# Expert rows that carry their own scale, shift and probabilities, parts of 8, 48 and 8 tiles, and additions during the last part

## The chip, the cores and the metric

The kernel runs on one core of a Trainium2 chip. The metric is the device time of one execution in microseconds (us), as the median of several runs. A span is the time from the first to the last instruction of one profiled execution. TensorE multiplies matrices (PE in the profile, PEld for its weight loads), VectorE is DVE, ScalarE is ACT, GpSimd is POOL, and SyncE (SP) issues most transfers. A q behind an engine's name (PEldq, ACTq) is that engine's sequencer: address arithmetic, semaphores, register loads.

## The reference

The input is 4 x 2048 tokens of 256 numbers. Two layers of an attention-like mixer and a feed-forward part are applied, each behind a layer norm and with a residual addition. The change touches only the last part, a mixture of experts:

```python
xn = layernorm(x)                               # per token: xn = x * rstd + shift
probs = softmax(xn @ router_w.T)                # 8 experts
topk_w, sel = top_k(probs, 2)                   # the weights are not renormalised
combine = (one_hot(sel, 8) * topk_w[..., None]).sum(axis=1)
h = einsum('td,eid->tei', xn, w1)               # gate and up, 512 each
y = h[..., 512:] * silu(h[..., :512])
x = x + einsum('tei,ehi,te->th', y, w2, combine)
```

## The kernel before

All is float32. Tokens lie in 64 tiles of 128 (one token per partition), and the residual `x` stays in SBUF as `[128, 64, 256]` through all stages. The stages run one after the other: load, attention, a feed-forward stage in quantised weights, a state-space stage, and `moe_stage`, each in one or more Blocks. A Block ends with a barrier over all engines.

`moe_stage` first routes: for each token it finds the two experts, and by prefix sums the place of each of its two copies in a list sorted by expert. The list is cut into slots of 128 rows, all of one expert; `te[n]` is the expert of slot n. Since the counts are only known on the chip, the number of slots is the largest that can be needed. The 64 tiles are cut into three parts (`PART_TILES`: 16, 32 and 16 tiles), each with its own list in HBM, `rows_in[part]`, and its own results, `rows_out[part]`. A part of t tiles has 2t+8 slots: 40, 72 and 40, together 152.

Block A: VectorE normalises the tiles of part 0 into a ring of four (`normalise_rows`, L2083), and GpSimd scatters each tile twice by indirect DMA to `rows_in` (`scatter_rows`, L2090): 32 DMAs for 16 tiles.

Block B is the loop over slots, written once and unrolled by four by `run_slots`. Each engine runs its own list of stages; a stage with lag k handles slot s-k in step s. In a step s, in program order:

- TensorE: `hidden(s)` (L2207: 8 passes of 512 columns), `turn_y(s-1)` (L2216: 4 transposes), `turn(s+1)` (L2198: 2 transposes of the loaded rows), `down(s-2)` (L2224: 8 passes of 256 columns). `hidden` and `down` each first read the expert of their slot from `te` into a register (`value_load`, L2202 and L2220).
- ScalarE: `silu(s)` (L2240), `take_xT(s+1)` (L2235: copies the transposed rows out of PSUM; `hidden(s+1)` waits for it), `take_out(s-2)` (L2245: copies the result out of PSUM).
- VectorE: `multiply(s)` (L2255), `take_yT(s-1)` (L2260).
- SyncE: `load(s+4)` (L2159), `store(s-2)` (L2163). All loads of a part wait until GpSimd says it is `placed`.
- GpSimd: normalises and scatters the tiles of parts 1 and 2 (96 DMAs), then, once all stores of part 0 have landed, fetches both rows of each tile of part 0 (`fetch_rows`, L2099), multiplies each by its weight (L2148) and adds it to `x` (L2151); then the same for part 1. It also issues the output of four tiles at a time (L2110).

Block C: GpSimd fetches the rows of the last 16 tiles (32 DMAs) in a ring of four tiles, VectorE multiplies and adds them (L2276), SyncE sends them out.

## Time and profile before

| | us |
|---|---|
| median of 3 runs (3464.24 to 3478.53) | 3477.01 |
| the profiled execution, its own time | 3470.67 |
| its span | 3468.9 |
| TensorE busy | 2880.2 (83%) |
| Block B, from the first load's issue to the last result copy | 2526.4 to 3419.0 |
| Block C to the end of the span | 3421.3 to 3468.9 |

Busy time is the sum over an engine's instructions. TensorE's matmuls are pipelined, so that a busy TensorE is one without gaps rather than one at its peak. The idle time of an engine that is not the bottleneck costs nothing.

### The profile page before, as it was taken

Reading aid. Unit: us, or ns where it says so; the run is one execution under the profiler, and the core shown is the slowest. Engines: PE = TensorE matmul, PEld = TensorE weight load, DVE = VectorE, ACT = ScalarE, POOL = GpSimd, SP = SyncE. Lnnn points to the kernel's source line nnn. Section 1 sums busy time; section 2 is a strip of 40 time slices with the busy share of each in tenths; the row PEclk is TensorE's granted clock in tenths of the full one; section 3 lists DMA queues with packets and bytes.
Section 4 is the critical chain, followed back from the end, with each engine's and each line's share of the span. In section 5 each row is a group of like instructions: output and inputs, shape, how many; then the busy total and the mean of one; then the engine's idle time right before and its main releaser. Section 6 shows DMA issues by size and latency. Waiting matters only on the chain. (4 is left out here: it accounts for less than half of the span.)

```text
span 3468.9 us, 51778 instructions
## 1 busy us (share of the span) xinstructions
PE 2880.2 (83%) x17132; PEld 2001.3 (58%) x17133; DVE 1719.9 (50%) x2908; ACT 1005.5 (29%) x2250; POOL 993.1 (29%) x1048
## 2 busy tenths in 40 slices
PE   5898888888888499999976777776289999999994
PEld 2676676667667266666653344764246666666662
DVE  4464455455446888888855453337512222222222
ACT  2343333343333222222212233651012222222220
POOL 1001001001000455555531222224277081001885
PEclk9998888998988699999996887558689999999997
DMA  3000000000000500000000000006133131111333
GB/s 114 2 1 2 2 2 2 2 2 2 2 2 21 207 29 1 0 0 0 0 15 19 31 25 24 1 8 214 62 118 121 46 106 57 45 45 54 103 109 102
DMA packets 89603, 146.95 MB, mean 42 GB/s; under 512 B 12824, under 2 KB 67736, under 8 KB 89240
## 3 DMA queue, kind: packets, MB, share of 16 engines
q1 hardware_dynamic: 75400, 104.66, 9.0%
q0 software_dynamic: 14016, 39.86, 3.5%
q8 instruction: 109, 1.79, 0.2%
q14 instruction: 78, 0.64, 0.1%
HBM read 71.08 MB, written 73.40 MB: 42 GB/s over the span
## 5 line engine op out<-in xcount | busy, mean ns | idle before, releaser
L2207 PE MATMUL moe_ps<-moe_w,moe_xT 128*128 x1216 | 549.8, 595 | 1.7 <-ACT moe_xT L2235 1.7
L2255 DVE TENSOR_TENSOR moe_y<-moe_sg,moe_ps 128x512 f32<-128x512 f32 x152 | 104.6, 688 | 705.1 <-PE moe_ps L2207 669.8
L2207 PEld LDWEIGHTS moe_ps<-moe_w,moe_xT 128*128 128x128 f32 x1216 | 231.9, 191 | 230.0 <-issue 222.3
L1141 PE MATMUL ffn_ps_gu<-ffn_w_gu_T,ffn_xqT 128*128 128x352 f32 x1024 | 322.7, 469 | 5.0 <-DVE ffn_h L1106 4.5
L2224 PE MATMUL moe_ps<-moe_w,moe_yT 128*128 x1216 | 287.5, 379 | 0.0
L331 POOL TENSOR_TENSOR x<-x,att_bo 128x256 f32 x64 | 46.3, 758 | 794.3 <-DVE att_xn L350 794.3
L1141 PEld LDWEIGHTS ffn_ps_gu<-ffn_w_gu_T,ffn_xqT 128*128 128x128 f32 x1024 | 190.7, 191 | 122.1 <-issue 25.5
L2099 POOL DMA_INDIRECT moe_ya<-rows_out,moe_pos x128 | 125.0, 977 | 469.1 <-issue 341.0
L1162 PE MATMUL ffn_ps_y<-ffn_w_d_T,ffn_hqT 128*128 128x256 f32 (+1 forms) x768 | 195.3, 396 | 51.2 <-ACT ffn_hqT L1030 49.9
L2224 PEld LDWEIGHTS moe_ps<-moe_w,moe_yT 128*128 128x128 f32 x1216 | 219.3, 190 | 23.6
L1162 PEld LDWEIGHTS ffn_ps_y<-ffn_w_d_T,ffn_hqT 128*128 128x128 f32 (+1 forms) x768 | 135.2, 189 | 100.8 <-ACT ffn_hqT L1030 66.4
L1049 POOL TENSOR_TENSOR ffn_ah<-ffn_ah,ffn_mh 128x704 f32<-128x704 f32 x64 | 108.6, 1697 | 294.1 <-DVE ffn_ah L859 294.1
L1020 ACT ACTIVATE ffn_sg<-ffn_ps_gu 128x704 f32<-128x704 f32 x64 | 48.7, 761 | 468.2 <-PE ffn_ps_gu L1141 468.2
L2090 POOL DMA_INDIRECT rows_in<-moe_xr,moe_pos x128 | 125.9, 983 | 121.7 <-DVE moe_xr L2083 84.3
L2235 ACT COPY moe_xT<-moe_ps 128x256 f32<-128x256 f32 x152 | 56.6, 373 | 346.5 <-PE moe_ps L2198 346.5
L2240 ACT ACTIVATE moe_sg<-moe_ps 128x512 f32<-128x512 f32 x152 | 90.8, 597 | 204.8 <-PE moe_ps L2207 204.8
L801 PEld LDWEIGHTS att_ps<-att_w,att_e1T 128*128 128x128 f32 x1024 | 132.0, 202 | 3.9
L1714 PE MATMUL ssm_ps<-ssm_sq,ssm_average 128*128 128x64 f32 x304 | 100.9, 436 | 37.0 <-ACT ssm_sq L1687 36.6
L801 PE MATMUL att_ps<-att_w,att_e1T 128*128 128x34 f32 x1024 | 126.6, 281 | 0.0
L2216 PEld LDWEIGHTS moe_ps<-ident,moe_y 128*128 128x128 f32 x608 | 75.9, 141 | 79.8 <-issue 79.7
L418 DVE SCALAR_TENSOR_TENSOR att_wi<-att_ps,att_eyes 128x512 f32<-128x512 f32 x72 | 49.6, 689 | 144.7 <-PE att_ps L694 144.7
L638 PE MATMUL att_ps<-att_xnT,att_wqkv 128*128 128x512 f32 x256 | 118.5, 621 | 0.0
(347 smaller groups left out, 5564.7 us busy)
## 6 DMA issues: line engine op xcount, KB each, us to landing
rows_in<-ffn_zeros SPq DMA_DIRECT2D x38, 512.0 KB, 5.4
moe_xi<-rows_in SPq DMA_DIRECT2D x152, 128.0 KB, 2.1
rows_out<-moe_yo SPq DMA_DIRECT2D x152, 128.0 KB
x<-in_hidden SPq DMA_DIRECT2D x8, 1024.0 KB, 12.0
gate_scratch<-ssm_gate SPq DMA_DIRECT2D x16, 512.0 KB, 2.6
ssm_gin<-gate_scratch SPq DMA_DIRECT2D x16, 512.0 KB, 3.7
moe_w<-in_w1T SPq DMA_DIRECT2D x2, 4096.0 KB, 19.6
out<-x POOLq DMA_DIRECT2D x12, 512.0 KB, 3.6
```

The costliest lines, as they stand in the source:

```text
L638: ins = pe.matmul(ps[:, 2 + m, :], wqkv[:, k, m * P:(m + 1) * P], xnT[:, g % 2, k, :], start=(k == 0), stop=(k == KD - 1))
L801: ins = pe.matmul(ps[:, 6, p * 2 * (DH + 1):(p + 1) * 2 * (DH + 1)], e1T[:, t % 2, p, :], w2[:, p, :, :].rearrange("p h d -> p (h d)"), st ...
L1049: pool.tensor_tensor(ah[:, slot, :], ah[:, slot, :], mh[:, slot, :], ALU.subtract).then_inc(s["gh"], 1)
L1141: ins = pe.matmul(ps_gu[:, n, 0:FF_HALF], xqT[:, slot, k * P:(k + 1) * P], w_gu_T[:, k, n * FF_HALF:(n + 1) * FF_HALF], start=(k == 0), st ...
L1162: ins = pe.matmul(ps_y[:, 0:D], hqT[0:w, slot, k * P:(k + 1) * P], w_d_T[0:w, k, :], start=(k == 0), stop=(k == KF - 1))
L1714: pe.matmul(ps[:, 5 + h, 0:CHUNKS], average[:], sq[:, h, :], start=True, stop=True).then_inc(vs[h], 1)
L2090: pool.indirect_dma_start(out=rows_in[part_of(i)], out_offset=bass.IndirectOffsetOnAxis(ap=pos[:, n, i:i + 1], axis=0), in_=xr[:, i % SC, ...
L2099: pool.indirect_dma_start(out=ya[:, i % SC, n, :], out_offset=None, in_=rows_out[part_of(i)], in_offset=bass.IndirectOffsetOnAxis(ap=pos[: ...
L2207: ins = pe.matmul(ps[:, 1 + 2 * slot + half, :], xT4[:, slot, k * P:(k + 1) * P], w1[:, k, bass.ds(expert * (2 * INTER) + half * INTER, IN ...
L2224: ins = pe.matmul(ps[:, 6 + slot, 0:D], yT[:, slot, k * P:(k + 1) * P], w2[:, k, bass.ds(expert * D, D)], start=(k == 0), stop=(k == KI - 1))
L2240: act.activation(sg[:, slot, :], ps[:, 1 + 2 * slot, :], ACT.Silu).then_inc(s["sg"], 1)
L2255: dve.tensor_tensor(y[:, slot, :], sg[:, slot, :], ps[:, 2 + 2 * slot, :], ALU.mult).then_inc(s["y"], 1)
```

## The change

- `x` becomes a view of `rows`, `[128, 64, 266]`: behind the 256 numbers of a token lie its scale (`rstd`), its shift and its 8 probabilities, which three VectorE copies write in the router. The tile pitch in every stage's use of `x` goes from 1024 to 1064 bytes, and so does the pitch of `rows_in`.
- The scatters send the raw rows (`scatter_part`), without a normalisation or a ring before them. All count on one semaphore.
- VectorE normalises each slot after it is loaded (`arrive`, lag -2), and `turn` waits for that.
- ScalarE's `take_xT` now reads the slot's expert into a register and copies that expert's probability of each row into `wrow`; `take_out` multiplies by it, so that the fetched rows need only be added.
- The parts are 8, 48 and 8 tiles, and a part has 2t+7 slots: 23, 103 and 23, together 149.
- GpSimd fetches and adds the 8 tiles of part 0 (`OWN_PAIRS`), and then only fetches: 28 pairs of tiles (4 DMAs each) in a ring of 4 pairs. VectorE adds one pair in each step of the last part (`combine`, lag 5), and the last 5 pairs behind the loop. SyncE sends two pairs at a time. Block C is gone.
- In the router, the comparison of slot numbers is made for each part over its own slots. In the feed-forward stage two buffers share memory, and the clearing of `rows_in` follows the new width.

```diff
-        self.x = sb("x", [P, TILES, D])
+        self.rows = sb("x", [P, TILES, ROW])
+        self.x = self.rows[:, :, 0:D]
...
-PART_TILES = (TILES // 4, TILES // 2, TILES // 4)
+PART_TILES = (TILES // 8, TILES - TILES // 4, TILES // 8)
...
-PART_SLOTS = tuple(2 * tiles + EXPERTS for tiles in PART_TILES)
+PART_SLOTS = tuple(2 * tiles + EXPERTS - 1 for tiles in PART_TILES)
...
+                    dve.tensor_copy(sh.rows[:, :, ROW_PROBS:ROW], lg[:])
+                    dve.tensor_copy(sh.rows[:, :, ROW_SCALE:ROW_SCALE + 1], sh.rstd[:, :, None])
+                    c.link(dve.tensor_copy(sh.rows[:, :, ROW_SHIFT:ROW_SHIFT + 1], sh.shift[:, :, None]))
...
+        def scatter_part(pool, part):
+            for i in tiles_of(part):
+                for n in range(2):
+                    pool.indirect_dma_start(
+                        out=rows_in[part], out_offset=bass.IndirectOffsetOnAxis(ap=pos[:, n, i:i + 1], axis=0),
+                        in_=sh.rows[:, i, :], in_offset=None).then_inc(s["scattered"], 16)
+            pool.wait_ge(s["scattered"], 32 * (PART_FIRST[part] + PART_TILES[part]))
...
+        def add_pair(eng, pair, u):
+            eng.wait_ge(fetched[u], 16 * (pair - (u - PHASE) % 4) + 64)
+            for n in range(2):
+                for e in range(2):
+                    i = PAIR_TILE + 2 * pair + e
+                    ins = eng.tensor_tensor(sh.x[:, i, :], sh.x[:, i, :], ya[:, u, e, n, :], ALU.add)
+                ins.then_inc(s["fin"], 1)
+                if n == 0:
+                    eng.wait_ge(s["fin"], 2 * pair + 1)
...
 def load(n, slot, u, part, place):
     sp.wait_ge(s["placed"], part + 1)
-    at_least(sp, s["tx4"], n - 3)
+    at_least(sp, s["xt4"], n - 3)
...
-                    run_slots(sp, PART_SLOTS, [(-4, load), (2, store)])
+                    run_slots(sp, PART_SLOTS, [(-4, load), (2, store), (6, send)])
...
+                    stored(1)
+                    for pair in range(LATE_PAIRS):
+                        if 2 * pair == PART_TILES[1]:
+                            stored(2)
+                        at_least(pool, s["fin"], 2 * (pair - 3))
+                        fetch_pair(pool, PAIR_TILE + 2 * pair, (pair + PHASE) % 4, fetched[(pair + PHASE) % 4])
...
 def turn(n, slot, u, part, place):
-                        pe.wait_ge(load_sems[u], (n - u) * 4 + 16)
+                        pe.wait_ge(s["xa"], n + 1)
...
 def take_xT(n, slot, u, part, place):
                         act.wait_ge(s["tx4"], n + 1)
                         at_least(act, s["h"], 2 * (n - 1))
+                        expert = act.value_load(te[0:1, bass.ds(n, 1)], min_val=0, max_val=E8 - 1)
+                        at_least(act, s["yo"], n - 3)
+                        act.copy(wrow[:, u:u + 1], xi[:, u, bass.ds(expert + ROW_PROBS, 1)]).then_inc(s["ww"], 1)
                         act.copy(xT4[:, slot, :], ps[:, 0, 0:D]).then_inc(s["xt4"], 1)
...
-                        act.copy(yo[:, slot, :], ps[:, 6 + slot, 0:D]).then_inc(s["yo"], 1)
+                        act.wait_ge(s["ww"], n + 1)
+                        act.activation(yo[:, slot, :], ps[:, 6 + slot, 0:D], ACT.Copy, scale=wrow[:, u:u + 1]).then_inc(s["yo"], 1)
...
+                    def arrive(n, slot, u, part, place):
+                        dve.wait_ge(load_sems[u], (n - u) * 4 + 16)
+                        dve.tensor_scalar(xi[:, u, 0:D], xi[:, u, 0:D], xi[:, u, ROW_SCALE:ROW_SCALE + 1],
+                                          xi[:, u, ROW_SHIFT:ROW_SHIFT + 1], ALU.mult, ALU.add).then_inc(s["xa"], 1)
...
+                    run_slots(dve, PART_SLOTS, [(0, multiply), (1, take_yT), (-2, arrive), (5, combine)])
+                    for pair in range(LOOP_PAIRS, LATE_PAIRS):
+                        add_pair(dve, pair, (pair + PHASE) % 4)
```

## Rows read from the trace of the kernel before

**Rows 1.** Block B from 2780 to 3180 us: busy time, granted clock, DMA
```profile
2780.00:3180.00 400.00, 400.00 (x1511) 250.45 (x1510) 87.72 (x137) 92.24 (x206) 86.39 (x99) 1.00 0.20 61
```

**Rows 2.** Timeline of ScalarE, `take_xT(23)`: start us, length us, what
```profile
2662.77 0.37 ACT L2235 COPY moe_xT<-moe_ps 128x256 f32<-128x256 f32 x1 [1.77 <-PE moe_ps L2198]
```

**Rows 3.** Timeline of one steady step, all engines
```profile
3005.35 0.69 DVE L2255 TENSOR_TENSOR moe_y<-moe_sg,moe_ps 128x512 f32<-128x512 f32 x1 [4.44 <-PE moe_ps L2207]
...
3005.59 0.38 PE L2198 MATMUL moe_ps<-ident,moe_xi 128*128 128x128 f32 x2
...
3005.96 0.68 DVE L2260 COPY moe_yT<-moe_ps 128x512 f32<-128x512 f32 x1
3006.01 0.37 ACT L2235 COPY moe_xT<-moe_ps 128x256 f32<-128x256 f32 x1 [1.77 <-PE moe_ps L2198]
3007.32 0.41 PEld L2207 LDWEIGHTS moe_ps<-moe_w,moe_xT 128*128 128x128 f32 x2
...
3007.97 0.19 PEld L2207 LDWEIGHTS moe_ps<-moe_w,moe_xT 128*128 128x128 f32 x1 [0.24 <-issue]
```

**Rows 4.** Timeline of a step without `down`, where TensorE waits for ScalarE
```profile
2541.53 0.37 ACT L2235 COPY moe_xT<-moe_ps 128x256 f32<-128x256 f32 x1 [1.77 <-PE moe_ps L2198]
...
2542.03 0.30 PEld L2207 LDWEIGHTS moe_ps<-moe_w,moe_xT 128*128 128x128 f32 x2 [0.78 <-issue]
...
2542.57 0.19 PEld L2207 LDWEIGHTS moe_ps<-moe_w,moe_xT 128*128 128x128 f32 x1 [0.24 <-issue]
```

**Rows 5.** Timeline of Block A's first and last scatter, Block B's first GpSimd row
```profile
2481.32 1.29 POOL L2090 DMA_INDIRECT rows_in<-moe_xr,moe_pos  x1 [84.33 <-DVE moe_xr L2083]
...
2520.84 0.96 POOL L2090 DMA_INDIRECT rows_in<-moe_xr,moe_pos  x1 [0.30 <-DMA rows_in<-moe_xr,moe_pos]
2526.70 0.55 POOL L2083 TENSOR_SCALAR moe_xr<-x,rstd,shift 128x256 f32<-128x256 f32 x1 [4.89 <-POOLq L2113]
```

**Rows 6.** Timeline of the last steps and Block C
```profile
3413.18 0.68 DVE L2260 COPY moe_yT<-moe_ps 128x512 f32<-128x512 f32 x1
...
3418.64 0.37 ACT L2245 COPY moe_yo<-moe_ps 128x256 f32<-128x256 f32 x1 [1.35 <-PE moe_ps L2224]
3422.18 1.02 POOL L2099 DMA_INDIRECT moe_ya<-rows_out,moe_pos  x1 [20.86 <-PEq L2265]
...
3461.01 0.95 POOL L2099 DMA_INDIRECT moe_ya<-rows_out,moe_pos  x1 [0.30 <-issue]
...
3463.77 1.01 DVE L2276 SCALAR_TENSOR_TENSOR x<-moe_ya,moe_weight,x 128x256 f32<-128x256 f32 x2 [1.46 <-DMA moe_ya<-rows_out,moe_pos]
```

**Rows 7.** One register load of `hidden`: durations in ns, first and last start
```profile
L2202 PEldq FUSED_REGOPS  x2: 42/96/151, 3003.5 to 3003.9; - x2
L2202 PEldq TENSOR_LOAD <-moe_te x1: 304/304/304, 3003.6 to 3003.6; - x1
L2202 PEldq SEQ_ASSERT  x1: 18/18/18, 3004.1 to 3004.1; - x1
```

**Rows 8.** All register loads of `down`: ns min, median, max
```profile
L2220 PEldq TENSOR_LOAD <-moe_te x152: 296/302/906, 2542.7 to 3415.3; - x152
```

**Rows 9.** ScalarE's copies back to back, in the feed-forward stage
```profile
1205.76 0.26 ACT L1030 COPY ffn_hqT<-ffn_ps_h 64x128 f32<-64x128 f32 x1
1205.92 0.38 ACT L1014 COPY ffn_xqT<-ffn_ps_x 128x256 f32<-128x256 f32 x1
1206.18 0.61 ACT L1007 ACTIVATE ffn_xn<-x,shift,rstd 128x256 f32<-128x256 f32 x1
```

**Rows 10.** VectorE, groups by shape and line: 256 columns
```profile
L2024 DVE TENSOR_TENSOR moe_ca<-moe_cb 128x256 f32<-128x256 f32 x1 | 0.4, 424 | 0.0
...
L2083 DVE TENSOR_SCALAR moe_xr<-x,rstd,shift x16: 405/454/468, 2480.5 to 2513.1; 128x256 f32<-128x256 f32 x16
```

**Rows 11.** Router: the comparison of all slot numbers
```profile
2469.08 1.95 DVE L2052 TENSOR_TENSOR moe_cmp<-moe_slot_no,moe_small 1x1728 f32<-1x1728 f32 x1
```

**Rows 12.** The first stage, loading `x`: busy VectorE, clock, DMA share, GB/s
```profile
10.00:20.00 10.00, 0.00 (x0) 0.00 (x0) 8.82 (x27) 0.00 (x0) 0.00 (x0) 1.00 1.10 348
```

More of the change, by code:

```diff
@@ L24 @@
 KF = -(-FF // P)
+EXPERTS = 8
+ROW_SCALE, ROW_SHIFT, ROW_PROBS = D, D + 1, D + 2
+ROW = D + 2 + EXPERTS
 ZERO_ROWS = 4
@@ L896, in ffn_stage @@
         inv = sb("inv", [P, P])
-        zeros = sb("zeros", [P, ZERO_ROWS * D])
+        zeros = sb("zeros", [P, ZERO_ROWS * ROW])
         ps_x = pb("ps_x", [P, 512])
@@ L1860, in moe_stage @@
         xn tx xt lg lt rexp rmath counts
-        rn placed yw tx4 xt4 h sg y ty yt d yo fin sent outd""" + " " +
+        scattered placed xa ww tx4 xt4 h sg y ty yt d yo sent fin own added own_sent""" + " " +
         " ".join(f"in{i}" for i in range(4)) + " " + " ".join(f"st{i}" for i in range(2)) + " " +
-        " ".join(f"g{i}" for i in range(4)) + " " + " ".join(f"sc{i}" for i in range(4)))
+        " ".join(f"g{i}" for i in range(4)))
     with ExitStack() as ctx:
@@ L2163, in store, with send @@
                         sp.dma_start(rows_out[part][bass.ds(place * P, P), :], yo[:, slot, :]).then_inc(store_sems[slot], 16)
-                    run_slots(sp, PART_SLOTS, [(-4, load), (2, store)])
-                    for q in store_sems:
-                        sp.wait_ge(q, 16 * SLOTS // 2)
+                    def send(n, slot, u, part, place):
+                        if part == PARTS - 1 and (u - PHASE) % 2:
+                            send_pairs(sp, place)
+                    run_slots(sp, PART_SLOTS, [(-4, load), (2, store), (6, send)])
+                    for parity, q in enumerate(store_sems):
+                        sp.wait_ge(q, 16 * ((SLOTS + 1 - parity) // 2))
+                    for pair in range(LOOP_PAIRS, LATE_PAIRS):
+                        if pair % 2:
+                            send_pairs(sp, pair)
+                    sp.wait_ge(s["sent"], 16 * (LATE_PAIRS // 2))
                 @block.gpsimd
@@ L2190, in _, with stored @@
-                    pool.wait_ge(s["sent"], 16 * (PART_FIRST[-1] // OG))
+                        scatter_part(pool, part)
+                        pool.sem_inc(s["placed"], 1)
+                    def stored(part):
+                        done = SLOT_FIRST[part] + PART_SLOTS[part]
+                        for parity, q in enumerate(store_sems):
+                            pool.wait_ge(q, 16 * ((done + 1 - parity) // 2))
+                    stored(0)
+                    for pair in range(OWN_PAIRS):
+                        fetch_pair(pool, 2 * pair, pair, s["own"])
+                        pool.wait_ge(s["own"], 64 * (pair + 1))
+                        for n in range(2):
+                            for e in range(2):
+                                x_ = sh.x[:, 2 * pair + e, :]
+                                ins = pool.tensor_tensor(x_, x_, ya[:, pair, e, n, :], ALU.add)
+                            ins.then_inc(s["added"], 1)
+                            pool.wait_ge(s["added"], 2 * pair + n + 1)
@@ L2260, in take_yT, with combine @@
                         dve.tensor_copy(yT[:, slot, :], ps[:, 5, :]).then_inc(s["yt"], 1)
[L2262 to L2285 removed]
+                    def arrive(n, slot, u, part, place):
+                        dve.wait_ge(load_sems[u], (n - u) * 4 + 16)
+                        dve.tensor_scalar(xi[:, u, 0:D], xi[:, u, 0:D], xi[:, u, ROW_SCALE:ROW_SCALE + 1],
+                                          xi[:, u, ROW_SHIFT:ROW_SHIFT + 1], ALU.mult, ALU.add).then_inc(s["xa"], 1)
+                    def combine(n, slot, u, part, place):
+                        if part == PARTS - 1:
+                            add_pair(dve, place, u)
+                    run_slots(dve, PART_SLOTS, [(0, multiply), (1, take_yT), (-2, arrive), (5, combine)])
+                    for pair in range(LOOP_PAIRS, LATE_PAIRS):
+                        add_pair(dve, pair, (pair + PHASE) % 4)
 def build(nc, ap, out, gate_scratch, rows_in, rows_out):
@@ L2359 @@
     gate_scratch = nc.dram_tensor("gate_scratch", (P, TILES, D), F32, kind="Internal").ap()
-    rows_in, rows_out = ([nc.dram_tensor(f"{name}_{part}", (PART_SLOTS[part] * P, D), F32, kind="Internal").ap()
-                          for part in range(PARTS)] for name in ("rows_in", "rows_out"))
+    rows_in, rows_out = ([nc.dram_tensor(f"{name}_{part}", (PART_SLOTS[part] * P, width), F32, kind="Internal").ap()
+                          for part in range(PARTS)] for name, width in (("rows_in", ROW), ("rows_out", D)))
     build(nc, ap, out, gate_scratch, rows_in, rows_out)
```

129 lines of the change are left out of this document (36 added, 93 removed).

## The prediction

> **What bounds the kernel now.** I read the busy slices first, then the windows of the expert stage, then the timeline of one step, then the sequencers' rows. Everything the change adds or removes lies in `moe_stage`, and that stage has three stretches with different limits.
>
> Block A is set by GpSimd: 32 scatters, the first started at 2481.3, the last at 2520.8 [rows 5], so 39.5/31 = 1.27 us apart, and GpSimd enters Block B 5.9 us after the last start. VectorE's normalisation runs beside them.
>
> Block B is set by TensorE: in 400 us it was busy for 400.00, at a granted clock of 1.00 (2.4 GHz), while VectorE and ScalarE were busy for 22% and 23% [rows 1]. One step takes 5.82 us: 59 steps lie between the copy at 2662.77 and that at 3006.01 [rows 2, 3]. So a slot less is 5.82 us less, and anything put on another engine is free as long as it doesn't make TensorE wait. The narrowest place is ScalarE between `turn` and `hidden`: the transposes end at 3005.97, the copy `xT` runs to 3006.38, and the first weight load from it starts at 3007.32, when `down` has left the engine [rows 3].
>
> Block C is set by GpSimd and transfers: from the last result copy's end (3419.0) 3.2 us to the first fetch, 32 fetches over 3422.2 to 3461.0 (1.25 us apart), 2.76 us from the last fetch's start to VectorE, 1.0 us of additions, and 4.1 us of sending and barriers to the end of the span at 3468.9 [rows 6].
>
> **The change, part by part** (against the profiled execution, 3470.67 us; the median of the runs shown is 6.3 us above it).
>
> *Scatters of part 0.* 16 instead of 32 lie ahead of the loop: -16 x 1.27 = -20.3. VectorE's first normalisation (0.45 [rows 10]) goes from the path too: -0.5. Price of a scatter with 1064 instead of 1024 bytes per row: taken as unchanged, since 128 descriptors are made either way; bound below.
>
> *Router.* Comparisons shrink from 1728 to 184+824+184 = 1192 elements, twice; at 1.95 us for 1728 [rows 11] that is -1.2, less six more small instructions. Three copies into strided rows come to about 1 us (512, 64 and 64 elements at the same rate, with a start each). Together +0.5, bounds 0 and +2.
>
> *Three slots fewer*: 3 x 5.82 = -17.5, all on TensorE.
>
> *Normalising after the load.* `arrive(s+2)` and the four additions of a pair sit behind `take_yT` on VectorE, which ends at 3006.64 [rows 3]. A 256-column instruction takes 0.42 to 0.45 us [rows 10]; additions within a pair overlap partly, so 0.45 + 1.5 ends at 3008.6, and the next `multiply` comes at 3011.2 (5.82 after this one). `turn` needs `arrive` of the step before. Free in the steady loop; 0.5 us at its start. If a load were late, `multiply` and then TensorE would stand behind `arrive`, but loads are issued more than a step ahead of it. SyncE's `send(s-6)` waits for additions of the step before, so it holds no store.
>
> *ScalarE before `hidden`.* This is the cost that decides. After `tx4`, in order: the register load, the test against `yo`, an address operation, the copy of one column, then `xT`. TensorE's own load shows the chain: first operation 3003.5, load 3003.6 (0.304 long), second operation 3003.9, assertion 3004.1 [rows 7]: 0.6 to 0.7 us from the first to the assertion (the view rounds to 0.1; I take 0.67), after which about four short sequencer steps remain (assertion, count, address, issue to the engine). The four starts of the chain are 0.1 to 0.35 apart; I take 0.08 for each, 0.31 together. The small copy itself pushes `xT` only by what separates starts: 0.16 for 128 columns, 0.26 for 256 [rows 9], so 0.06 for one. Sum 0.67 + 0.31 + 0.06 = 1.04 us later.
> How much can be borne? Where TensorE has waited, its weight load starts 0.13 after the copy's end (2541.90 to 2542.03), and the third load follows 0.54 after the first, against 0.65 in the steady step [rows 3, 4], so a restart gives back 0.11. The latest harmless end of `xT` is 3007.32 - 0.13 + 0.11 = 3007.30; it ends at 3006.38 now. Slack 0.92, overrun 1.04 - 0.92 = 0.12 us per slot. The first three slots have no `down` to hide behind and pay 1.04 each, 3.1; the other 146 pay 0.12: +17.5. Bounds: 0, if the sequencer's small steps are nearer 0.05; 0.30 if the one-column copy doesn't overlap `xT`, and far more if the load is as slow as its longest, 0.91 instead of 0.30 [rows 8]. I take 0.12, as 152 loads have a median of 0.302.
> The Trainium skill bears on this ("DMA: Bandwidth & Descriptors", Latency and other measured facts): a `tensor_load` has a floor of some 600 ns. If that stood in place of the 0.36 between the load's start and the next operation, the overrun would be 0.36 instead of 0.12, and the result an estimated 35 us higher: by that rule it is rival 2 that comes out.
> `take_out` gets longer by a wait and a pointer: ScalarE is busy 23% of the time [rows 1], taken as free.
>
> *Part 1 in time?* GpSimd has 96 scatters, 1.27 apart, from 2526.7 or earlier [rows 5]: 122 us, plus 5 for landing (the whole 5.9 ahead of Block B held that and a barrier), a load (at most the 2.8 of a fetch [rows 6]) and `arrive` 0.5: 2657.0 on the old clock. `turn(23)` comes just before the copy at 2662.8 [rows 2], and the start of the loop is 3.6 us later now. Hidden, with 5 us to spare; meanwhile `store(17)` stands behind `load(23)` in SyncE's queue, and ScalarE's result buffers would feel that later still. The cover is gone at about 1.33 us a scatter.
>
> *The tail.* In the loop, fetching pair p+4 (4 x 1.26 = 5.0 us) waits for the addition of pair p, one per step, so GpSimd keeps up but is never more than four ahead. In the last step `take_yT` ends at 3413.9 [rows 6] and the additions of pair 17 at about 3415.4 on the old clock, which lets pair 21 be fetched; from there seven pairs, 28 fetches, are limited by GpSimd alone: last start 3415.4 + 27 x 1.26 = 3449.4, landed 2.76 later at 3452.2, 1.5 of additions, 4.1 to the end: 3457.8. Against 3468.9: -11.1. The 12 fetches of pairs 21 to 23 are why it isn't the 20 us that 16 fewer fetches suggest.
>
> *Wider tiles elsewhere.* All single-tile operations read contiguous 256 columns: 0. The load of `x` runs at 348 GB/s with the DMA engines full [rows 12], and writes now start at multiples of 1064 bytes: +1, bounds 0 and +5.
> The Trainium skill ("DMA: Bandwidth & Descriptors", How a descriptor splits into AXI transactions) counts an extra transaction for one that doesn't start at a multiple of 256 B; on a stage of 31 us that could be an estimated few us.
>
> Sum: -20.3 - 0.5 + 0.5 + 0.5 + 3.1 - 17.5 + 17.5 - 11.1 + 1 = -26.8: 3443.9 against the profiled 3470.67, 3450 against the median.
>
> **Rivals.**
> 1. *ScalarE isn't late*: sequencer steps of 0.05, or the load overlapping the wait. All fixed gains stay, -44.3: 3433. For it: ScalarE's sequencer may be quicker than TensorE's. Against: the load is in program order behind the wait.
> 2. *ScalarE later than I think*, overrun 0.18 to 0.42: gains are eaten, within 0.5% of before, 3460 to 3494. For it: a column copy that doesn't overlap gives 0.26, the longest loads more.
> 3. *The other side, slower*: overrun above 44.3/146 = 0.30 costs more than everything else brings, and from 0.42 the kernel is over 0.5% slower. Column copy without overlap (0.20 instead of 0.06) plus register loads at 0.6 instead of 0.30 gives 0.56: +82 - 44 = 3515. Against: the median of 152 loads.
> 4. *Wider rows slow the scatters* to, say, 1.6 us each: +5 ahead of the loop and 96 x 0.33 - 6 = 26 us of stall at slot 23: 3481, no change. Nothing in the rows speaks for it but the width.
>
> **How the numbers follow.** About 0.5% (17 us) can be told from no change. Forecast (overrun 0.03 to 0.18) 0.44; rival 1 0.18; rival 2 0.18; rival 3 0.12; rival 4 0.08. Faster: 0.44 + 0.18 - 0.02 = 0.60; same 0.18 + 0.05 + 0.02 = 0.25; slower 0.15. The likeliest case's own range is 3437 to 3460. The whole range goes from rival 1 with 5 us of spread, 3428, to an overrun of 0.36, 3485; above it lie rival 3 and the rest of 2 and 4.
>
> **What would show it.** In the timeline of a step: the start of `xT` about 7.0 us where it was 6.0, a gap of 0.1 on TensorE ahead of the L2207 loads, released by ScalarE, and a step of 5.94. 16 scatters ahead of the loop in 20 us. No gap at slot 23. 28 fetches at 1.26 behind the last `take_yT`. A step over 6.1 would make me wrong, as would a wait of VectorE for a fetch inside the loop.

## The result, and the profile after

The changed kernel took 3427.51 us (median of 4 runs, 3418.93 to 3432.18), the kernel before 3470.62 beside it (4 runs, 3462.66 to 3478.53): ratio 0.9875, 95% interval 0.9848 to 0.9901. It is faster, by some 43 us. The forecast was 3450 with a range from 3428 to 3485: the result lies half a microsecond below the range, and the way it came about is rival 1, "ScalarE isn't late", to which 3433 had been given. Times of one kernel differ by some 20 us between runs, so that the ratio says more than the microseconds: the range's ends over the 3477.01 that it was added to are 0.986 and 1.002, and 0.9875 lies inside. The likeliest case, 3437 to 3460, is missed either way.

The profiled execution took 3426.62 us, against 3470.67 before. The head of its page and the group in which a late ScalarE would show:

```profile
span 3424.8 us, 52388 instructions
PE 2866.6 (84%) x17066; PEld 1988.3 (58%) x17067; DVE 1778.9 (52%) x3122; ACT 1028.9 (30%) x2391; POOL 795.5 (23%) x813
...
L2219 PE MATMUL moe_ps<-moe_w,moe_xT 128*128 x1192 | 540.3, 596 | 4.2 <-ACT moe_xT L2250 4.2
```

In the whole loop `hidden` (now L2219) shows 4.2 us of waits for `xT`, and all three of them lie before 2560 us, in the first slots (gaps under 0.15 us are not counted there). The same stretch as [rows 1], with the same columns, has TensorE without a gap again; VectorE and ScalarE are busier (28% and 26%), GpSimd is idle:

```profile
2780.00:3180.00 400.00, 400.00 (x1515) 248.70 (x1514) 111.07 (x207) 105.01 (x276) 0.00 (x0) 1.00 0.16 46
```

The timeline of a steady step answers to [rows 3] (start, length, what):

```profile
3008.53 0.69 DVE L2271 TENSOR_TENSOR moe_y<-moe_sg,moe_ps 128x512 f32<-128x512 f32 x1 [4.14 <-PE moe_ps L2219]
...
3008.77 0.38 PE L2210 MATMUL moe_ps<-ident,moe_xi 128*128 128x128 f32 x2
3008.88 1.60 PEld L2236 LDWEIGHTS moe_ps<-moe_w,moe_yT 128*128 128x128 f32 x8
...
3009.74 0.41 DVE L2280 TENSOR_SCALAR moe_xi<-moe_xi 128x256 f32<-128x256 f32 x1
3009.90 0.19 ACT L2249 COPY moe_wrow<-moe_xi 128x1 f32 x1 [2.48 <-PE moe_ps L2210]
3009.99 0.36 ACT L2250 COPY moe_xT<-moe_ps 128x256 f32<-128x256 f32 x1
3010.50 0.41 PEld L2219 LDWEIGHTS moe_ps<-moe_w,moe_xT 128*128 128x128 f32 x2
```

The transposes end at 3009.15, `xT` ends at 3010.36: 1.21 us between the two (from the unrounded times), where it was 0.41 in [rows 3]. The chain on ScalarE's path has become 0.80 us longer, not 1.04. `down` leaves the weight load at 3010.48, and `hidden`'s load starts at 3010.50, without an idle entry: `xT` was there 0.14 us earlier. The rows of ScalarE's sequencer for that register load (durations in ns; first and last start, rounded to 0.1), which answer to TensorE's in [rows 7]:

```profile
L2247 ACTq FUSED_REGOPS  x2: 43/98/152, 3009.2 to 3009.6; - x2
L2247 ACTq TENSOR_LOAD <-moe_te x1: 277/277/277, 3009.3 to 3009.3; - x1
L2247 ACTq SEQ_ASSERT  x1: 18/18/18, 3009.7 to 3009.7; - x1
```

From the unrounded times it is 0.56 us from the first operation to the assertion, and 0.15 from the assertion to the one-column copy. TensorE's chain of [rows 7], unrounded, is 0.67 long, just as the prediction took it. ScalarE's is shorter in two ways: the load is 0.277 instead of 0.304, and between two entries of the sequencer lie 0.03 us instead of 0.06, three times. The medians over the slots are 0.56 on ScalarE and 0.67 on TensorE.

The start of the loop and the tail, the answers to [rows 5] and [rows 6]:

```profile
2478.59 1.15 POOL L2087 DMA_INDIRECT rows_in<-x,moe_pos  x1 [85.51 <-PEq L2128]
...
2497.76 0.96 POOL L2087 DMA_INDIRECT rows_in<-x,moe_pos  x1 [0.30 <-issue]
...
2506.31 0.36 ACT L2250 COPY moe_xT<-moe_ps 128x256 f32<-128x256 f32 x1
...
3378.01 0.69 DVE L2276 COPY moe_yT<-moe_ps 128x512 f32<-128x512 f32 x1
...
3378.36 0.94 POOL L2106 DMA_INDIRECT moe_ya<-rows_out,moe_pos  x1 [1.12 <-DVE x L2116]
...
3381.43 0.47 ACT L2261 ACTIVATE moe_yo<-moe_ps,moe_wrow 128x256 f32<-128x256 f32 x1 [1.25 <-PE moe_ps L2236]
...
3413.23 0.94 POOL L2106 DMA_INDIRECT moe_ya<-rows_out,moe_pos  x1 [0.30 <-issue]
...
3415.99 1.56 DVE L2116 TENSOR_TENSOR x<-x,moe_ya 128x256 f32<-128x256 f32 x4 [2.76 <-DMA moe_ya<-rows_out,moe_pos]
3417.58 0.38 SPq L2125 DMA_DIRECT2D out<-x  x1
```

Sixteen scatters, 1.28 us apart, and 28 fetches behind the last additions inside the loop, as forecast. What the forecast does not have is what ends the kernel. The sequencers at the last Block's end (length in ns, start): SyncE is ready at 3420.8. GpSimd's `DRAIN` is in the trace from 3399.0 on, while the fetches still run, and ends at 3423.4; the barrier waits for it. What counts is therefore its end, measured from the end of the last fetch.

```profile
L2149 POOLq DRAIN  x1: 24345/24345/24345, 3399.0 to 3399.0; - x1
...
L2149 SPq DRAIN  x1: 7/7/7, 3420.8 to 3420.8; - x1
...
L2149 SPq EVENT_SEMAPHORE  x1: 17/17/17, 3423.6 to 3423.6; - x1
```

In the kernel before, the same instruction had ended at 3465.1, with SyncE ready at 3467.9:

```profile
L2265 POOLq DRAIN  x1: 10246/10246/10246, 3454.8 to 3454.8; - x1
```

The two profiled executions, stretch by stretch (boundaries are the same instructions in both; the router's first row is its first normalisation, and the end is the span's):

| stretch | before | after | difference | forecast |
|---|---|---|---|---|
| start to the router's first row | 2399.2 | 2395.3 | -3.9 | +1.0 |
| router to the first scatter | 82.1 | 83.3 | +1.2 | +0.5 |
| first scatter to the first `xT` | 47.9 | 27.7 | -20.2 | -19.3 |
| first `xT` to `silu(3)` | 20.6 | 22.4 | +1.8 | +2.1 |
| `silu(3)` to the last `silu` | 861.0 | 844.9 | -16.1 | 0.0 |
| last `silu` to the last result copy's end | 8.1 | 8.3 | +0.2 | 0 |
| last result copy's end to the end | 49.9 | 42.9 | -7.0 | -11.1 |
| sum | | | -44.0 | -26.8 |

One row holds 16.1 of the 17.2 us by which the forecast missed. The others miss by up to 5 us each, with both signs, and that they come to only 1.1 together is luck: 4.9 us more than forecast were gained ahead of the router and 4.1 fewer in the tail.

### The profile page after: what moved, and what is told of

Same layout as the page of the kernel before. It is cut to its first block and busy times, and to the rows that moved or that the text cites. A ratio compares the mean times of both kernels' runs of the same rounds, so it can differ in the third digit from the quotient of the medians.

```text
span 3424.8 us, 52388 instructions
## 1 busy us (share of the span) xinstructions
PE 2866.6 (84%) x17066; PEld 1988.3 (58%) x17067; DVE 1778.9 (52%) x3122; ACT 1028.9 (30%) x2391; POOL 795.5 (23%) x813
## 3 DMA queue, kind: packets, MB, share of 16 engines
q8 instruction: 108, 1.77, 0.2%
## 5 line engine op out<-in xcount | busy, mean ns | idle before, releaser
L2219 PE MATMUL moe_ps<-moe_w,moe_xT 128*128 x1192 | 540.3, 596 | 4.2 <-ACT moe_xT L2250 4.2
L2219 PEld LDWEIGHTS moe_ps<-moe_w,moe_xT 128*128 128x128 f32 x1192 | 223.3, 191 | 233.4 <-issue 225.3
L2249 ACT COPY moe_wrow<-moe_xi 128x1 f32 x149 | 28.5, 191 | 430.1 <-PE moe_ps L2210 427.4
L2087 POOL DMA_INDIRECT rows_in<-x,moe_pos x128 | 123.4, 964 | 130.0 <-PEq L2128 85.5
## 6 DMA issues: line engine op xcount, KB each, us to landing
moe_w<-in_w1T SPq DMA_DIRECT2D x2, 4096.0 KB, 19.3
```

The source lines that it names most:

```text
L2087: pool.indirect_dma_start(out=rows_in[part], out_offset=bass.IndirectOffsetOnAxis(ap=pos[:, n, i:i + 1], axis=0), in_=sh.rows[:, i, :], in ...
L2219: ins = pe.matmul(ps[:, 1 + 2 * slot + half, :], xT4[:, slot, k * P:(k + 1) * P], w1[:, k, bass.ds(expert * (2 * INTER) + half * INTER, IN ...
```

## Experiments

Two questions stood after this: is it ScalarE's slack, and with what edge, and what makes the tail 4 us longer than worked out. Three kernels go to the first, three do one part of the change alone, and the rest go to the tail, the last two of them as a comparison of versions.

**No register load.** The probability of expert 0 is taken in every slot, so the output isn't the reference's.

```diff
-    expert = act.value_load(te[0:1, bass.ds(n, 1)], min_val=0, max_val=E8 - 1)
     at_least(act, s["yo"], n - 3)
-    act.copy(wrow[:, u:u + 1], xi[:, u, bass.ds(expert + ROW_PROBS, 1)]).then_inc(s["ww"], 1)
+    act.copy(wrow[:, u:u + 1], xi[:, u, ROW_PROBS:ROW_PROBS + 1]).then_inc(s["ww"], 1)
```

> The changed kernel without the register load in take_xT: wrow always takes the probability of expert 0 (so the weights are not those of the reference), all else is kept. Theory A (my prediction's step: the load makes xT 0.12 us too late in each slot): a step goes from 5.94 to 5.82, and the kernel is 17 us faster than the changed one, about 3410. Theory B (the chain of ScalarE fits into the slack of 0.92 us, since its sequencer takes 0.80 and not 1.04): the step stays at 5.82 to 5.83, and only the first three slots gain, 3 x 0.6 = 2 us: 3425 to 3427, against before a ratio of 0.987.

Measured: 3421.98 us (4 runs, 3406.90 to 3436.63), ratio to the kernel before 0.9858 [0.9809, 0.9906], which overlaps that of the changed kernel. A step is 5.8175 us, against a mean of 5.8266 with the load, and the time from `turn`'s end to `xT`'s end is 0.50. So the load and what hangs on it make up 0.71 of the 0.80 added, and the copy 0.09. Taking all of it out gives 0.009 us a step, 1.3 from `silu(3)` to the last `silu`: 0.7 of that are five single steps up to slot 33 (the longest 0.25 us too long), and the rest is 0.03 in every fourth step. Where no `down` hides the chain, from the first `xT` to `silu(3)`, it gives 2.8 us. In the steady loop the chain is hidden.

**Two register loads.** The same load is made once more.

```diff
+    expert0 = act.value_load(te[0:1, bass.ds(n, 1)], min_val=0, max_val=E8 - 1)
     expert = act.value_load(te[0:1, bass.ds(n, 1)], min_val=0, max_val=E8 - 1)
```

> The changed kernel with the register load of take_xT made twice; nothing else changes. The second load adds the 0.56 us that lie between the first operation and the assertion of ScalarE's chain in the profile of the changed kernel. Theory B (slack 0.92, chain 0.80): overrun 0.80 + 0.56 - 0.92 = 0.44 us per slot, the step goes to 6.26, the kernel 64 us slower than the changed one, 3490, slower than before. If the slack were larger than I worked out (say 1.3), the step would stay at 5.83 or 5.9 and the time under 3440. If theory A held (the overrun is there already), the step would grow by the full 0.56, the kernel by 83 us.

Measured: 3496.54 us (5 runs, 3486.16 to 3509.63), ratio 1.0086 [1.0058, 1.0114]: 69 us over the changed kernel, and slower than the kernel before. The timeline of a step:

```profile
3008.36 0.38 PE L2210 MATMUL moe_ps<-ident,moe_xi 128*128 128x128 f32 x2
3008.47 1.60 PEld L2236 LDWEIGHTS moe_ps<-moe_w,moe_yT 128*128 128x128 f32 x8
...
3010.20 0.37 ACT L2251 COPY moe_xT<-moe_ps 128x256 f32<-128x256 f32 x1
...
3010.70 0.30 PEld L2219 LDWEIGHTS moe_ps<-moe_w,moe_xT 128*128 128x128 f32 x2 [0.64 <-issue]
...
3011.24 0.19 PEld L2219 LDWEIGHTS moe_ps<-moe_w,moe_xT 128*128 128x128 f32 x1 [0.24 <-issue]
```

`xT` ends at 3010.57, the weight load starts 0.13 later, and the third load follows 0.54 after the first: the same two distances as in [rows 4]. TensorE's page row now waits 33.1 us for `xT` over the kernel; the rest of the delay is in the distances between its instructions. The chain is 1.75 us, the median step 6.24, so the overrun is 0.42, and 1.75 - 0.41 - 0.42 gives a slack of 0.92: the figure of the prediction. (With means instead of medians, 1.77 and 6.28, it is 0.90.) The slack was worked out rightly, and what was compared with it was not.

**One more small copy.** A second one-column copy, from the scale's column, between the first and `xT`.

```diff
     act.copy(wrow[:, u:u + 1], xi[:, u, bass.ds(expert + ROW_PROBS, 1)]).then_inc(s["ww"], 1)
+    act.copy(wrow2[:, u:u + 1], xi[:, u, ROW_SCALE:ROW_SCALE + 1])
```

> The changed kernel with a second one-column copy on ScalarE between the copy of the probability and xT (into a buffer that nothing reads). Theory B: the copy pushes xT by the 0.10 us that separate the starts of wrow and xT in the profile, the chain becomes 0.90 against a slack of 0.92: step 5.82 to 5.84, no difference, 3427 to 3430. If small copies on ScalarE don't overlap, the push is 0.19, the overrun 0.07 and the loss 10 us. Theory A: the overrun grows by 0.10, 15 us.

Measured: 3435.49 us (4 runs, 3418.35 to 3441.47), ratio 0.9885 [0.9841, 0.9928], not to be told from the changed kernel by its time. In the trace the copies start 3009.78, 3009.88 and 3009.97: one of them moves `xT` by 0.10 us, though it is 0.19 long. The chain is 1.30, the mean step 5.849, its median 5.818. At 0.89 us added, the kernel stands at the edge of the slack of 0.92, and only some steps pay: from slot 35 on, it is every fourth, whose chain is 1.37 long (0.96 added), with 0.07 us, and the one behind it with 0.04. One step pays 0.60, behind a single register load of 0.84 us. The whole is 3.2 us more than the changed kernel loses.

**The wider tiles alone**, in the kernel before: `x` at the new pitch, and the feed-forward stage's buffers sharing memory as in the change.

```diff
-        self.x = sb("x", [P, TILES, D])
+        self.rows = sb("x", [P, TILES, D + 10])
+        self.x = self.rows[:, :, 0:D]
```

> The kernel before, with only the tiles of x set 1064 instead of 1024 bytes apart in SBUF (and the two feed-forward buffers sharing memory, for the room). My prediction's term: +1 us (0 to +5) from the load of x. The profile of the changed kernel instead reaches the router 3.9 us earlier than before, and GpSimd's additions of 1024 columns to x take 2.18 instead of 2.35 us. If the width does that, this kernel reaches the router 2 to 4 us earlier and GpSimd's 1024-column additions take 2.18. If it is drift between runs, the router is reached within 1 us of 2399 and the additions take 2.35.

Measured: 3465.34 us (10 runs, 3456.08 to 3480.36), ratio 0.9984 [0.9965, 1.0003]: a gain of 0 to 12 us is left by the interval, a loss of over 1 us is not. The trace shows where a small one comes from. GpSimd's additions to `x`, before, with wide tiles alone, and after (ns, minimum, median, maximum):

```profile
L1816 POOL TENSOR_TENSOR x<-x,ssm_go x16: 2338/2352/2822, 2347.1 to 2391.5; 128x1024 f32<-128x1024 f32 x16
```

```profile
L1818 POOL TENSOR_TENSOR x<-x,ssm_go x16: 2170/2178/2639, 2349.4 to 2391.4; 128x1024 f32<-128x1024 f32 x16
```

```profile
L1822 POOL TENSOR_TENSOR x<-x,ssm_go x16: 2167/2177/2637, 2344.6 to 2387.4; 128x1024 f32<-128x1024 f32 x16
```

In the kernels with the wide pitch each of them is 0.17 us shorter. The router's first row does not come earlier here (2399.4 us, 2399.2 before), as the start of the feed-forward stage was late by 2.6. Counted from the barrier ahead of that stage it is 1280.9 us to the router here, 1283.3 before and 1281.1 after, and the 13 profiled executions fall into two groups: 1283.1 to 1283.8 us in the three with the narrow pitch, 1280.2 to 1281.8 in the ten with the wide one. Most of the difference lies between the barrier at 2137.8 us (2135.6 after) and the router, where these additions are: 261.4 to 261.6 us against 258.9 to 259.8. The feed-forward stage's shared buffers come with the wide pitch in all ten, so that the rest is not told apart from them. The load of `x`, for which +1 was forecast, costs nothing that can be seen.

**Fewer slots alone**, in the kernel before: 2t+7 a part, 149 instead of 152. The waits that count stores are written for odd numbers, too.

```diff
-PART_SLOTS = tuple(2 * tiles + EXPERTS for tiles in PART_TILES)
+PART_SLOTS = tuple(2 * tiles + EXPERTS - 1 for tiles in PART_TILES)
```

> The kernel before with 2t+7 instead of 2t+8 slots per part (39, 71 and 39, together 149), nothing else. The term of the sum: three slots fewer, 3 x 5.82 = -17.5 us, ratio 0.995. In the profile, the copy of the first transposed rows to the last result copy shortens by 17.5 and the step stays at 5.82. A rival would be that the odd counts disturb the order of the unrolled stretches and give a part of it back.

Measured: 3455.39 us (6 runs, 3444.76 to 3461.58) against 3470.21, ratio 0.9950 [0.9927, 0.9972]. The step stays at 5.8175, and from the first `xT` to the end of the last result copy it is 872.7 us instead of 889.8: -17.1 for a forecast of -17.5.

**Parts of 8, 48 and 8 alone**, in the kernel before, with its normalisation ahead of the scatters and its own way of adding.

```diff
-PART_TILES = (TILES // 4, TILES // 2, TILES // 4)
+PART_TILES = (TILES // 8, TILES - TILES // 4, TILES // 8)
```

> The kernel before with the parts alone changed to 8, 48 and 8 tiles (24, 104 and 24 slots). The scatters ahead of the loop gain 20 us. But GpSimd needs 3.16 us for a tile in the loop (normalise and two scatters), 48 tiles are 152 us against the 24 slots of part 0, 140 us with four of them taken off for the loads ahead: a stall of about 30 us at slot 24. And its own fetching and adding of 48 tiles, at about 6 us each = 280 us, starts when part 1 is stored and has only the 24 slots of part 2, 140 us, to hide behind: some 140 us behind the loop. Then 16 instead of 32 fetches by VectorE: -20. Sum: -20 + 30 + 140 - 20 = +130, about 3600. If the parts were good by themselves, it would be -40.

Measured: 3629.22 us, one run, against 3470.21: 159 us slower. The loop starts early (26.4 us from the first scatter to the first `xT`). Then two things go wrong. GpSimd needs 3.16 us a tile, since it normalises each one before it scatters it twice, so part 1 is late at slot 23, and what stalls is a result buffer, whose store stands behind the load in SyncE's queue:

```profile
2660.41 1.00 POOL L2090 DMA_INDIRECT rows_in<-moe_xr,moe_pos  x1 [0.28 <-POOL moe_xr L2083]
...
2661.96 0.37 ACT L2245 COPY moe_yo<-moe_ps 128x256 f32<-128x256 f32 x1 [19.61 <-DMA rows_out<-moe_yo]
2662.23 0.60 ACT L2240 ACTIVATE moe_sg<-moe_ps 128x512 f32<-128x512 f32 x1
```

From one `silu` to the next it is 22.63 us there, 16.8 more than a step, where about 30 had been expected. In the changed kernel the same place is quiet: the last scatter of part 1 starts at 2623.3, the load of slot 23 is issued at 2625.8, and `arrive` takes it at 2636.8. Second, the last part lasts for 23 slots, 134 us, and in that time GpSimd alone can't fetch, weigh and add 48 tiles at 6.3 us a tile. When the last result copy ends, at 3416.1, it still has work until its last fetch at 3619.5, and from that copy to the end of the span it is 211.4 us instead of 49.9. So the split into 8, 48 and 8 has no worth of its own. It needs scatters without a normalisation and additions off GpSimd; the two were not run one at a time.

**A small GpSimd instruction behind the fetches.** The `DRAIN` of GpSimd ended 9.2 us after the last fetch, 3.1 in the kernel before. The first guess was that it pays for the uninterrupted fetches, and that any other instruction between them would let it pay earlier.

```diff
     fetch_pair(pool, PAIR_TILE + 2 * pair, (pair + PHASE) % 4, fetched[(pair + PHASE) % 4])
+    if pair < 20:
+        pool.memset(junk[:, pair:pair + 1], 0.0)
```

> The changed kernel with a memset of one column on GpSimd behind the fetches of each of the pairs 0 to 19. In the profiles GpSimd's last drain ends 9.2 us after its last fetch (112 fetches without another GpSimd operation), 3.1 us in the kernel before (32 fetches); ahead of Block B it took 1.36 us for 16 scatters and 2.68 for 32. Theory: about 0.083 us for each indirect DMA are put off until GpSimd is next asked to drain or to compute. Then the memsets pay for the first 80 in the slack of 0.8 us per step, the last drain ends 3 us after the last fetch, and the end is set by SyncE's last transfer: 2.7 us sooner from the last fetch to the end (8.9 instead of 11.6). If only a drain pays for them, the last drain stays at 9.2.

Measured: 3422.52 us, one run. The last fetch starts at 3409.57, ends at 3410.5, and the `DRAIN` ends at 3419.73, still 9.2 us later. The guess fell: memsets don't shorten it.

**The additions one step earlier.** `combine` with lag 4 and `send` with lag 5, so that one more pair is fetched inside the loop.

```diff
-run_slots(sp, PART_SLOTS, [(-4, load), (2, store), (6, send)])
+run_slots(sp, PART_SLOTS, [(-4, load), (2, store), (5, send)])
...
-run_slots(dve, PART_SLOTS, [(0, multiply), (1, take_yT), (-2, arrive), (5, combine)])
+run_slots(dve, PART_SLOTS, [(0, multiply), (1, take_yT), (-2, arrive), (4, combine)])
```

> The changed kernel with combine at lag 4 instead of 5 and send at 5 instead of 6. The number of fetches behind the loop is set by the ring of four pairs and by the additions' place: one pair fewer, 24 instead of 28, so the last fetch starts 5.0 us earlier after the last result copy (26.3 instead of 31.3 us). Its first fetch has one step less to land, which should do: the stores of part 1 land in step 128, the four fetches take 5, the landing 2.8, and the additions of step 130 come 2 steps later. If that were too late, VectorE would wait once and TensorE with it, visible as one long step after slot 126.

Measured: 3416.57 us, one run. From the end of the last result copy to the last fetch it is 26.1 us instead of 31.3: four fetches at 1.29. To the end of the span, 37.7 instead of 42.9. No step behind slot 126 got longer; the long one at slot 32 (6.36 us) stands in the run with the memsets too. The tail is the queue of fetches that was forecast, with something behind it that doesn't depend on the queue's length: again 9.2 us from the last fetch to the end of the `DRAIN`.

**Two drains.** GpSimd drains once behind part 0's additions, and once after 12 of the 28 pairs.

```diff
+    pool.drain()
     stored(1)
     for pair in range(LATE_PAIRS):
...
         fetch_pair(pool, PAIR_TILE + 2 * pair, (pair + PHASE) % 4, fetched[(pair + PHASE) % 4])
+        if pair == 11:
+            pool.drain()
```

> The changed kernel with two more drains on GpSimd: one behind its own part (129 DMAs since the Block began), one behind the fetches of pair 11 (48 more); 64 fetches are left for the end. The memsets of the run before did not shorten the last drain (9.2 us after the last fetch), so they pay for nothing. Theory: a drain pays for each indirect DMA since the drain before. Then the three drains would last in the ratio of 128, 48 and 64, and the last would end 3 to 5 us after the last fetch; the end of the span would come 11.1 - 2.7 = 8.4 us after the last fetch's start. Rival: the last drain waits for something else (the queue's own book-keeping behind a fast run of fetches) and still ends 9.2 us after the last fetch, whatever was drained before.

Measured: 3422.55 us, one run, beside 3471.29 for the kernel before. The fetches around the inner drain, and the rows of the three drains in order of time:

```profile
3323.42 0.95 POOL L2106 DMA_INDIRECT moe_ya<-rows_out,moe_pos  x1 [0.30 <-issue]
3329.07 0.94 POOL L2106 DMA_INDIRECT moe_ya<-rows_out,moe_pos  x1 [4.70 <-issue]
```

```profile
L2196 POOLq DRAIN  x1: 5925/5925/5925, 2698.5 to 2698.5; - x1
```

```profile
L2204 POOLq DRAIN  x1: 8884/8884/8884, 3319.5 to 3319.5; - x1
```

```profile
L2149 POOLq DRAIN  x1: 20217/20217/20217, 3398.3 to 3398.3; - x1
```

The inner drain ends 3.97 us (3328.34) after the 48th fetch has ended (3324.37), and TensorE doesn't notice, since the pairs are ahead. The last one then ends 5.28 us after the last fetch (3413.20 to 3418.49) instead of 9.2. In these two it is 0.083 us for each indirect DMA since the drain before: 48 x 0.083 = 3.97, 64 x 0.083 = 5.3. The first drain does not fit. It stands behind 128 indirect DMAs (112 scatters and 16 fetches), for which 0.083 each would be 10.6 us, and it is 5.9 us long. The ratio of 128, 48 and 64 that was expected is so borne out in its last two terms alone. From the last result copy to the end of the span the kernel takes 39.6 us instead of 42.9.

**All of it together.** The register load goes ahead of the waits for the transposes and for `h`, `combine` gets lag 4 and `send` lag 5, the ring of fetched pairs has 5 places instead of 4 (the last part's loop is unrolled for that), and GpSimd drains after 12 pairs.

```diff
 def take_xT(n, slot, u, part, place):
+    expert = act.value_load(te[0:1, bass.ds(n, 1)], min_val=0, max_val=E8 - 1)
     act.wait_ge(s["tx4"], n + 1)
     at_least(act, s["h"], 2 * (n - 1))
-    expert = act.value_load(te[0:1, bass.ds(n, 1)], min_val=0, max_val=E8 - 1)
...
-        at_least(pool, s["fin"], 2 * (pair - 3))
-        fetch_pair(pool, PAIR_TILE + 2 * pair, (pair + PHASE) % 4, fetched[(pair + PHASE) % 4])
+        at_least(pool, s["fin"], 2 * (pair - RING + 1))
+        fetch_pair(pool, PAIR_TILE + 2 * pair, pair % RING, fetched[pair % RING])
+        if pair == 11:
+            pool.drain()
...
-run_slots(dve, PART_SLOTS, [(0, multiply), (1, take_yT), (-2, arrive), (5, combine)])
+run_slots(dve, PART_SLOTS, [(0, multiply), (1, take_yT), (-2, arrive), (4, combine)], flat=(PARTS - 1,))
```

> A version of the changed kernel with what the runs point to. (1) The register load of take_xT ahead of its waits: the chain behind the transposes goes from 1.21 to about 0.65 us, no slot waits, and the first three slots gain 0.6 each: 2 to 3 us. (2) Additions one step earlier and a ring of five pairs instead of four (VectorE's last stretch is written out instead of looped, for the ring's sake): 20 instead of 28 fetches behind the loop, 10 us. (3) A drain of GpSimd behind the fetches of pair 11: 3 us at the end. Together 15 us less than the changed kernel: 3410 where that takes 3425, ratio to before 0.983. From the last result copy to the end of the span: 30 us instead of 42.9. If the drain in the loop makes GpSimd late, VectorE waits for a fetch and a long step stands somewhere behind slot 138.

**The changed kernel again**, unedited, on the same chip as the last.

> The changed kernel once more, for the comparison on the same chip: 0.9875 of the kernel before (3427 where that takes 3471), the step at 5.827 us, 42.9 us from the last result copy to the end of the span.

Measured, both beside 11 runs of the kernel before (3472.34): the later version 3411.63 us (6 runs, 3395.64 to 3431.31), ratio 0.9846 [0.9815, 0.9876]; the changed kernel 3435.16 (6 runs, 3417.43 to 3443.59), ratio 0.9892 [0.9861, 0.9923], with 0.9875 expected. The later version is the faster of the two by its medians, and its gain over the changed kernel is 0.0046 of the time, 16 us, by the ratios (23.5 us by the medians); the two intervals still overlap a little, so that the times alone do not settle it. Its profiled execution shows what of that it owes to its edits. ScalarE in a step, the end, and the inner drain:

```profile
3006.81 0.19 ACT L2255 COPY moe_wrow<-moe_xi 128x1 f32 x1 [1.85 <-PE moe_ps L2216]
3006.91 0.37 ACT L2256 COPY moe_xT<-moe_ps 128x256 f32<-128x256 f32 x1
...
3361.19 0.47 ACT L2267 ACTIVATE moe_yo<-moe_ps,moe_wrow 128x256 f32<-128x256 f32 x1 [1.25 <-PE moe_ps L2242]
...
3385.02 0.95 POOL L2110 DMA_INDIRECT moe_ya<-rows_out,moe_pos  x1 [0.30 <-issue]
...
3387.73 1.55 DVE L2120 TENSOR_TENSOR x<-x,moe_ya 128x256 f32<-128x256 f32 x4 [2.71 <-DMA moe_ya<-rows_out,moe_pos]
3389.31 0.38 SPq L2129 DMA_DIRECT2D out<-x  x1
```

```profile
L2207 POOLq DRAIN  x1: 15715/15715/15715, 3288.4 to 3288.4; - x1
```

With the load ahead of the waits the chain from `turn` to `xT` is 0.59 us instead of 1.21, and a step is 5.8175 to the end. The tail, from the end of the last result copy to the end of the span (3393.8), is 32.1 us instead of 42.9: 23.4 to the last fetch's start instead of 31.3, and the `DRAIN` ends 5.28 after that fetch has ended. Expected were 30 us, with 10 fewer from the fetches; it is 8.0. The ring is not what limits them any more: the inner drain holds GpSimd until 3304.1, and its 64 fetches behind it follow each other 1.27 us apart without one wait for an addition, so that a part of the drain's time comes back in the tail. From the router's first row to the end of the span it is 1013.9 us, against 1029.5 (1029.4 in the changed kernel's run here): 15.6 less, as much as the ratios say. The rest of the difference of the two profiled executions (3395.64 and, for the changed kernel here, 3427.41) arises ahead of the router, in stages that are the same in both.

## Why the prediction missed

**What bounds the kernel: right.** TensorE's loop is still set by TensorE alone, at 5.82 us a step and a granted clock of 1.00, and GpSimd sets what lies on both sides of it: the scatters ahead, and the fetches and its `DRAIN` behind.

**The step that failed: "Sum 0.67 + 0.31 + 0.06 = 1.04 us later".** It is 0.80: 0.56 from the first operation to the assertion, 0.15 for "about four short sequencer steps", and 0.10 to the start of `xT`. The reading of TensorE's rows was right, 0.67 unrounded too. What failed was to take it for ScalarE's: there the same chain is 0.11 shorter, by 0.03 in the load and 0.03 in each of three gaps. Behind the assertion, four steps of 0.08 were counted. TensorE's next operation does start 0.08 behind its assertion; but in most slots ScalarE's trace has a single operation between the assertion and the copy, 0.06 behind the one and 0.09 ahead of the other. The small copy cost 0.10 instead of 0.06, the other way. The trace of the kernel before held one register load of ScalarE, in the state-space stage, from which the gap could have been read, though not the length: this load is 0.488 long, and its next operation starts 0.03 behind its end.

```profile
L1703 ACTq TENSOR_LOAD <-ssm_flag x1: 488/488/488, 2333.5 to 2333.5; - x1
L1703 ACTq FUSED_REGOPS  x1: 178/178/178, 2334.0 to 2334.0; - x1
L1703 ACTq SEQ_ASSERT  x1: 33/33/33, 2334.2 to 2334.2; - x1
```

The slack of 0.92 from [rows 3, 4] was right: the run with two loads gives 0.90 to 0.92. So 0.12 of overrun was in truth 0.12 of slack left over, and the term +17.5 was +1.3. Of the 17.2 us between sum and result this is 16.1. The mechanism that was forecast, a TensorE that waits for `xT` in each slot, did not take place; rival 1, which the prediction had at 3433 and a chance of 0.18, did, for the reason it named ("sequencer steps of 0.05", and a ScalarE sequencer quicker than TensorE's). Its 3433 is -44.3 us, the profiled executions differ by -44.0; that the two agree so closely is luck too, as its other terms miss by the same 4.9 and 4.1 in opposite directions. The edge was as near as the prediction took it to be. One more small copy stands on it, and one more load (+0.54 in the chain) turns 1.25% faster into 0.9% slower, which is rival 3's mechanism.

The Trainium skill's floor of some 600 ns for a `tensor_load` ("DMA: Bandwidth & Descriptors", Latency and other measured facts) is not what these runs show for the load itself: ScalarE's is 0.28 us long in the median. It is near the whole of a load with its operations: 0.56 on ScalarE, 0.67 on TensorE, and 0.54 added by the second one. With 0.6 for the load alone, an estimate from that page, the chain would be 0.32 longer than measured and over the slack.

**The tail: -11.1 forecast, -7.0 measured.** The place of the first of the 28 fetches was right (3.5 us ahead of the end of the last result copy; 3.6 forecast), as were the 2.76 from the last fetch to VectorE. Missed were 0.9 in the 27 distances (1.29 instead of 1.26), and 3.1 behind the additions, for which the 4.1 of the kernel before had been taken over. Of these, 2.6 are GpSimd's `DRAIN`: in the kernel before it had ended, 2.9 us ahead of the barrier, in [rows 6]'s stretch "of sending and barriers", and so was not seen as a term. In the changed kernel, with 112 fetches at the end of Block B instead of 32 in a Block of their own, it ends 9.2 us after the last fetch instead of 3.1 and becomes the last thing.

**Scatters of part 0: -19.3 forecast with the start of the loop, -20.2 measured.** The distances are 1.28 after, for 1064 bytes a row, and 1.27 before, so the width costs next to nothing and rival 4 is out. The 0.9 more fits the `DRAIN` at the end of Block A, which is 1.36 us long behind 16 scatters, where it was 2.68 behind 32:

```profile
L2113 POOLq DRAIN  x1: 2676/2676/2676, 2523.5 to 2523.5; - x1
```

```profile
L2128 POOLq DRAIN  x1: 1362/1362/1362, 2500.4 to 2500.4; - x1
```

**Three slots fewer: -17.5 forecast, -17.1 measured** with that part alone, and without a trace in the step. **First slots: +2.1 forecast, +1.8 measured.** **Router: +0.5 forecast, +1.2 measured**, within its bounds. **Part 1 in time: right**, with 8.8 us between the landing of slot 23's load (issued at 2625.8, 2.1 us on its way by the page) and its `arrive`, and no gap; the run with the split alone shows that without raw rows that cover is gone, and that the stall comes through the result buffers, as the prediction said.

**Wider tiles: +1 forecast, nothing lost.** Behind the barrier ahead of the feed-forward stage they come with 2.2 us less, and the bounds had no gain in them. The other 1.7 of the 3.9 us arise ahead of that barrier and can't be put down to the change: over the profiled executions of the kernels shown here it is reached between 1099.7 and 1118.9 us.

**The base.** The median of the runs shown ahead of the prediction was 3477.01; beside the experiments the kernel before has 3470.21 to 3472.34, and 3470.62 beside the changed kernel. Against those 6 us, the sum on the profiled execution was the better anchor: it gave 3443.9.

## What to carry to other kernels

When a cost is set against a slack of nearly the same size, the difference is worth nothing until both are read on the engine that will pay. Here the slack was right, and so was the chain for TensorE; ScalarE's is 0.24 us shorter than what was made of it, and that was worth 16 us. Put a register load ahead of the wait and not behind it: here the chain falls from 1.21 to 0.59 us. And in a stretch that ends the kernel, list every engine's last instruction, those that end early too, since the change may be what makes one of them last.

## What the runs showed of the hardware

- GpSimd's `DRAIN` takes time for indirect DMAs that have long landed. After an earlier drain it ends 3.97 us behind the last of 48 and 5.28 behind the last of 64, 0.083 for each; at Block A's end it is 1.36 long for 16 and 2.68 for 32. Memsets between the DMAs don't shorten it (9.2 us with and without), a drain between them does (5.28). It is not a plain count, though: the first drain of that run is 5.9 us long behind 128 of them; in the later version the inner drain ended 5.4 us after the 48th fetch, with no drain before it in the Block, while the one of 9.2 us also had 112 scatters and 16 fetches of the same Block before its 112 fetches. What is paid for there stays open.
- GpSimd's additions of 128x1024 numbers took 2.18 instead of 2.35 us in the kernel before with tiles of `x` 1064 instead of 1024 bytes apart, and those of 128x256 in the attention stage 0.70 instead of 0.73.
- The sequencers differ: a register load with its operations, up to the assertion, took 0.56 us on ScalarE and 0.67 on TensorE (medians of the changed kernel), with 0.03 and 0.06 us between two entries. From the assertion to the start of the copy that uses it ScalarE took 0.15, and a one-column copy of 0.19 us delayed the next by 0.10.
- Single register loads take longer, 0.50 us at most among ScalarE's in the changed kernel and 0.84 in the run with one more small copy, where it cost a step 0.60.
